# Scatters of the routed rows dealt out singly over the steps of the first pipeline, and six weight transposes moved behind it

**Profiler page.** The page is one execution under the profiler, slowest core; times in us unless marked ns, Lnnn a source line. Parts: engine busy times, 40 slices in busy tenths (PEclk is TensorE's granted clock), DMA queues, the critical chain, the costliest instruction groups (busy, mean ns, idle before and its releaser), DMA issues.

```text
span 1735.0 us, 51613 instructions
## 1 busy us (share of the span) xinstructions
PE 1546.6 (89%) x20165; PEld 1261.6 (73%) x20165; DVE 1184.8 (68%) x3036; ACT 985.2 (57%) x1983; POOL 710.9 (41%) x605
## 2 busy tenths in 40 slices
PE   5999999998299999938889999999999999999965
PEld 3777777776289999936667777777877778777743
DVE  5787888865432222236568988888888887878765
ACT  3887777763144444414445666656666566666654
POOL 2335666764511111145544544445445453333300
PEclk9999999986599999969889999999999999999986
DMA  9999930000187777510000000000000000000000
GB/s 291 395 387 380 373 113 23 29 29 23 58 275 234 226 229 232 174 43 24 23 21 17 18 19 21 23 20 20 24 20 23 21 20 14 11 12 17 7 9 17
DMA packets 95622, 169.86 MB, mean 98 GB/s; under 512 B 11984, under 2 KB 43728, under 8 KB 95152
## 3 DMA queue, kind: packets, MB, share of 16 engines
q1 hardware_dynamic: 82800, 140.35, 24.8%
q0 software_dynamic: 11600, 26.10, 4.8%
q10 hardware_dynamic: 1008, 0.40, 0.1%
HBM read 75.71 MB, written 91.10 MB: 96 GB/s over the span
## 4 chain that ended last, share of the span: by engine, by line
PE 26%; DVE 11%; issue 10%; ACT 8%; POOL 1%; another core or an unknown queue 1%; DMA 0%; ACTq 0%; DVEq 0%
PE L1psM L1176 6%; PE L1psY L1127 3%; PE L1psY L1119 3%; PE L1psY L1134 3%; PE L1psT L1168 2%; ACT L1PT L1289 2%; PE L1psS L1145 2%; DVE L1am L1535 2%; ACT L1hc L1306 1%; PE L1psT L1154 1%; PE L1psF L1193 1%; DVE L1hs L1530 1%; PE L1psF L1201 1%; ACT L1KT L1268 1%; ACT L1OT L1294 1%
## 5 line engine op out<-in xcount | busy, mean ns | idle before, releaser
L1606 POOL TENSOR_TENSOR L1sc<-L1sc,L1rden 128x1024 f32<-128x1024 f32 x64 | 138.6, 2165 | 282.5 <-DVE L1rden L1497 282.4
L916 ACT ACTIVATE GhT<-GpsH,Gwx 128x256 f32<-128x256 f32 x284 | 118.6, 470 | 152.5 <-PE GpsH L890 151.0
L790 POOL TENSOR_TENSOR L0sc<-L0sc,L0top 128x1024 f32<-128x1024 f32 x64 | 121.6, 1900 | 171.9 <-DVE L0top L548 171.7
L1601 POOL TENSOR_TENSOR L1sc<-L1sc,L1top 128x1024 f32<-128x1024 f32 x64 | 121.8, 1904 | 164.2 <-DVE L1top L1488 164.2
L1318 ACT ACTIVATE L1z<-L1psF,L1nround,L1scl 128x512 f32<-128x512 f32 x51 | 39.6, 777 | 233.6 <-DVE L1scl L1543 233.6
L932 DVE TENSOR_TENSOR Gyg<-GpsY,Gwx 128x256 f32<-128x256 f32 x71 | 30.1, 424 | 194.5 <-PE GpsY L898 194.5
L1127 PEld LDWEIGHTS L1psY<-L1xnT,L1WQ 128*128 128x128 f32 x1024 | 132.6, 197 | 32.9 <-issue 17.7
L1176 PE MATMUL L1psM<-L1WO,L1OT 128*128 128x128 f32 x1024 | 129.4, 279 | 30.2 <-DVE X L1549 30.2
L1119 PE MATMUL L1psY<-L1cx,L1WK 128*128 128x128 f32 x1024 | 139.9, 281 | 12.0 <-DMA L1cx<-in_ctxT 12.0
L1127 PE MATMUL L1psY<-L1xnT,L1WQ 128*128 128x128 f32 x1024 | 146.5, 288 | 1.7 <-ACT L1xnT L1263 1.3
L1176 PEld LDWEIGHTS L1psM<-L1WO,L1OT 128*128 128x128 f32 x1024 | 119.2, 192 | 36.0 <-issue 34.8
(11 more groups left out here) (248 smaller groups left out, 3799.9 us busy)
## 6 DMA issues: line engine op xcount, KB each, us to landing
Gwx<-in_experts SPq DMA_DIRECT2D x71, 579.0 KB, 4.1
rows_in<-L0zero SPq DMA_DIRECT2D x1, 33792.0 KB, 93.3
rows_out<-L0zero SPq DMA_DIRECT2D x1, 33792.0 KB
Gxg<-rows_in SPq DMA_DIRECT2D x71, 128.0 KB, 3.6
rows_out<-Gyg POOLq DMA_DIRECT2D x71, 128.0 KB, 3.9
L1cx<-in_ctxT SPq DMA_DIRECT2D x64, 64.0 KB
out<-X SPq DMA_DIRECT2D x64, 64.0 KB, 1.7
L0ctxT<-in_ctxT SPq DMA_DIRECT2D x1, 2560.0 KB, 19.4
```

Of the source, the lines that this page charges most:

```text
L790: nc.gpsimd.tensor_tensor(sc[:, t % 4, :, :], sc[:, t % 4, :, :], top[:, t % 2, :].unsqueeze(2).broadcast_to([P, H, S]), ALU.subtract).the ...
L916: nc.scalar.activation(hT[:, u, m, :], psH[:, u, m, :], ACT.Gelu, bias=wx[:, w, ob1 + m:ob1 + m + 1]).then_inc(s["h_ready"], 1)
L1601: nc.gpsimd.tensor_tensor(sc[:, t % SR, :, :], sc[:, t % SR, :, :], broad(top[:, t % 2, :]), ALU.subtract).then_inc(s["shifted"], 1)
L1606: nc.gpsimd.tensor_tensor(sc[:, t % SR, :, :], sc[:, t % SR, :, :], broad(rden[:, t % 2, :]), ALU.mult).then_inc(s["probs_ready"], 1)
```

**Starting point.**

| what | before |
| --- | --- |
| time, median of 3 | 1741.57 us (1741.16 to 1747.0) |
| the profiled execution | 1736.73 us, span 1735.0 us |
| TensorE (PE) busy | 1546.6 us (89%) |
| VectorE, ScalarE, GpSimd busy | 1184.8, 985.2, 710.9 us |
| scatters (L796) | 128, 124.5 us busy on GpSimd |
| shifts (L790) | 64, 121.6 us busy on GpSimd |

**Task.**

```
x = x + tanh(g_xattn[0]) * xattn0(layernorm(x), ctx)          # 16 heads of 8, decay bias
x = x + tanh(g_ffn[0])   * experts(layernorm(x))
      logits = ln(x) @ router_w.T + router_b ; top 2 of 8 ; gates
      expert e: gelu(ln(x) @ W1[e].T + b1) @ W2[e].T + b2
x = x + tanh(g_xattn[1]) * xattn1(layernorm(x), ctx, mask)    # 16 heads of 64
x = x + tanh(g_ffn[1])   * conv_ffn(layernorm(x))
```

**Change tried.**

`sent` holds single scatters (tile, choice) now. Up to step 66 a step sends two (even k) or three (odd k) of those that wait, from step 67 on up to six. `prepared` holds the tiles whose rows VectorE writes in that step, those whose first scatter is sent there. The groups become ready in the same steps as before. All six weight halves are transposed and copied behind the last step.

```diff
-        sent = [[] for _ in range(STEPS)]
-        for r in range(NR):
-            for t in range(FIRST[r], LAST[r] + 1):
-                k = step_of(r, R_SEL) + 1
-                while len(sent[k]) >= (1 if k < 56 else 2) or any(sent[k + 1:]):
-                    k += 1
-                sent[k].append(t)
+        sent, prepared, waiting = [[] for _ in range(STEPS)], [[] for _ in range(STEPS)], []
+        for k in range(STEPS):
+            for r in range(NR):
+                if step_of(r, R_SEL) + 1 == k:
+                    waiting.extend((t, c) for t in range(FIRST[r], LAST[r] + 1) for c in range(2))
+            sent[k] = waiting[:2 + k % 2 if k < NT + LS else 6]
+            waiting = waiting[len(sent[k]):]
+            prepared[k] = [t for t, c in sent[k] if c == 0]
...
-                if 0 <= k - NT - LV - 1 < 6:
-                    turn_weight(k - NT - LV - 1)
+            for n in range(6):
+                turn_weight(n)
...
-                if 0 <= k - NT - LV - 1 < 6:
-                    take_weight(k - NT - LV - 1)
+            for n in range(6):
+                take_weight(n)
...
-                for t in sent[k]:
+                for t in prepared[k]:
                     rows(t)
...
-            def scatter(t):
+            def scatter(t, c):
                 pool.wait_ge(s["xr_ready"], t + 1)
-                for k in range(2):
-                    nc.gpsimd.indirect_dma_start(xs, bass.IndirectOffsetOnAxis(ap=slot[:, t, k:k + 1].bitcast(U32), axis=0),
-                                                 xr[:, t % XR, :], None).then_inc(out[t % XR], 16)
+                nc.gpsimd.indirect_dma_start(xs, bass.IndirectOffsetOnAxis(ap=slot[:, t, c:c + 1].bitcast(U32), axis=0),
+                                             xr[:, t % XR, :], None).then_inc(out[t % XR], 16)
...
-                for t in sent[k]:
-                    scatter(t)
+                for t, c in sent[k]:
+                    scatter(t, c)
```

**Predicted.** The prediction took TensorE to set the first pipeline's pace, about 5.8 us per step. Gains of 13 us from evener scatters and 4 us in the tail made 17 of 1741.6 us: 1724.5 us, range 1716 to 1736.

**Outcome.** Slower: a run takes 0.81% more time than it did.

| | before | after |
| --- | --- | --- |
| time, median | 1742.05 us (26 runs) | 1757.79 us (26 runs) |
| ratio to the kernel before | | 1.0081, 95% interval 1.006 to 1.0103 |
| the profiled execution | 1736.73 us | 1766.91 us |
| step 23 to step 55 (start of the shift to start of the shift) | 188.7 us | 208.2 us |
| of it with TensorE's clock at 1.2 GHz | 6.8 us | 44.4 us |

The kernel became 0.8% slower, about 14 us. The execution that was profiled is one of the slower ones of after, and that of before one of the faster ones, so the traces differ by 30 us. Of these, 4.6 us lie before step 23, where both kernels do the same. The traces show where the time lies; how much it is stands in the ratios. The stretches of the table are read from the timelines, and the time at half clock from the trace's record of the granted clock.

A forecast was written before the change was run, and what follows sets the result against it.

The forecast's parts named there:

- The step that failed: Pipeline steps with three scatters: shift 1.9 us plus 3 x 1.24 is at most 5.6 us on GpSimd, under TensorE's 5.8.
- The strongest other way: Steps 23 to 55: late shifts idle TensorE, its clock falls, 32 steps lose 0.6 us each; about 1748 us, chance 0.05.
- Steps 56 to 66: Where four scatters and a shift took 6.85 us: two or three let ten steps take 58 to 62, gaining 13 us.
- The tail: From step 67 on: six scatters per step and steps without weight transposes bring rows earlier and close gaps, gaining 4 us.
- The transposes: Six weight matrices behind the last step: some 12 us at the low clock, hidden by the backlog of scatters.

**Why the prediction was wrong.**

**The main cause.** The kernel was forecast to gain 17 us (1724.5 us) and lost about 14. The change puts three scatters in a row into a step of the steady part (steps 23 to 55), and that disturbs TensorE, which sets the pace there. In the kernel before, with nothing changed but the scatters of these steps (three and one in turn instead of two and two), the time rose by 2.1% (ratio 1.0212, 1.016 to 1.0263). In the changed kernel, with these steps put back to two scatters and one tile each, the time fell from 0.8% above the kernel before to 0.5% below it (0.9946, 0.9916 to 0.9975).

**The step that failed.** The prediction compared sums: 1.9 us for the shift and three scatters of 1.24 us make 5.6 us, less than a step of 5.8, so the three-scatter steps were priced at nothing. The sum was nearly right (the scatters came every 1.27 us), and GpSimd was fast enough. In steps 24 to 55 of the changed kernel a shift started at most 0.16 us after VectorE's maxima were there, against 0.09 us where GpSimd had been idle. What was missing is that the third scatter in a row reaches TensorE by another way than the pipeline's waits. Where it ends beside the value matmuls (32 small ones in each step), TensorE stops for about half a microsecond, though these matmuls wait for nothing among each other. The second scatter of a step never did this: with its end inside them, the 32 weight loads kept their 0.88 us in all 10 cases at full clock, and with the third's they took 1.19 to 1.82 us in all 7. A fill of 0.97 us on GpSimd in the place of the third scatter left the time alone (ratio to the kernel before 0.9981, 0.994 to 1.0021), so the occupation of GpSimd is not it.

**The clock makes the loss large.** In the profiled executions the steps 23 to 55 took 208.2 us instead of 188.7. TensorE's clock was at 1.2 GHz for 44.4 us of them instead of 6.8. It fell six times, each time 1.3 to 3.3 us after the end of a third scatter, and not once in these steps with the fill in its place. In the kernel before it fell twice in these steps without a third scatter, which makes its 6.8 us. Steps that lie wholly at half clock took 9.6 to 10.6 us instead of 5.8, so each microsecond at half clock loses about 0.4. The 37.6 us more make about 15 to 16 of the 19.5 us, an estimate. The rest is left for the stops themselves. In the longest stretch at half clock among these steps of the changed kernel, the clock stayed low although TensorE had work all the time (busy time by stretch, columns PE, PEld, DVE, ACT, POOL, PEclk, DMA share, GB/s; first the changed kernel, then the same stretch of the kernel before):

```profile
252.00:276.00 24.00, 24.00 (x187) 18.26 (x184) 12.95 (x36) 11.07 (x24) 12.12 (x10) 0.52 0.06 21
```

```profile
252.00:276.00 24.00, 23.48 (x328) 18.39 (x327) 20.78 (x60) 19.04 (x44) 16.31 (x13) 1.00 0.08 26
```

In "TensorE: Matmul & The Clock Gate", section "Part 1: The HAM clock gate", the Trainium skill says that the low clock is the default and that activity releases it. The first half agrees with the falls of the clock behind the stops. By the second, one would expect the clock to come back while TensorE is busy for all of 24.00 us. In the first row it did not, and the row decides.

**The strongest other way.** The prediction named a loss in just these steps, with 0.6 us for each of 32 steps and 1748 us, but by a late shift, and gave it 5%. The place was right, and so was the size per step in the profiled executions (19.5 us over 32 steps are 0.6 each), but by luck, for the mechanism was not the one that was named. The shifts of these steps were late by less than 0.1 us, and with the fill on GpSimd some came 0.64 us after VectorE's maxima and nothing was lost.

**Steps 56 to 66: right in kind, too large.** Four scatters and a shift took 6.85 us, longer than TensorE's step, and two or three were to bring 13 us. With the steady part put back, the stretch from step 55 to 66 took 71.8 and 71.2 us in two kernels, instead of 80.7 and 79.6 in the kernel before and in the one with only the transposes moved. That is 8 to 9 us. Only six of these steps sent four scatters before, about 1 us too long each. The larger part of what the stretch took over 5.8 us per step came with the clock, at half for 27.3 us (about 11 us at 0.4 each, an estimate). There are three-scatter steps in the new order too, and 17.1 us still ran at half clock. In the changed kernel itself even this gain is absent from its profile (79.9 us, 37.5 at half clock).

**The tail: wrong in sign.** Six scatters per step and freed steps were to close gaps of 4 us. The stretch from the last shift to the last scatter was 61.8 us, instead of 57.8. With six per step GpSimd only comes sooner to the point where it waits for the next rows: 10.78 us in one piece in the changed kernel. With four per step, the transposes still last and the steps 23 to 55 put back, the stretch was 59.0 us. That the steps 71 to 75 would get shorter without the transposes was wrong as well: from the first scatter of step 71 to that of step 75 it is 12.5 us before (434.50 to 447.00) and 12.4 after (461.78 to 474.18), and the gap of 2.49 us that was to close is one of 2.50 us. GpSimd waits there for rows from VectorE. From the first scatter of step 71 to the end of the last it is 32.9 us in both kernels, so the 4 us were lost between the last shift and step 71. There the kernel before had the full clock for 5.5 us and the changed one for 0.9, and this and the six per step were not parted.

**The transposes: right.** They were expected to take some 12 us and to hide behind the scatters. From the first weight load to the end of the sixth copy they took 12.6 us. The last copy ends at 493.93 us, the last scatter at 494.74. Moved alone they changed nothing that can be measured (ratio 1.0009, 0.9974 to 1.0044), though the last copy then ended 1.7 us after the last scatter.

**A smaller cause.** The dealing also makes VectorE write the rows of two tiles in some steps and of none in others. Two and none in turn cost 0.4% in the kernel before (1.0039, 1.0007 to 1.007). The changed kernel's rows are less uneven than that, and what they cost in it is not shown.

**Left open.** By which way a third indirect DMA in a row holds up TensorE is not known. The traces show when, not why. Nor do they show whether a third scatter set apart from the other two in the same step would do it. Nor is it known why the clock stays low for 20 us and more under full load in some places and comes back quickly in others.

**What to carry to other kernels.**

Spread indirect DMAs evenly over the steps of a pipeline that TensorE paces, and do not put a third one in a row just because GpSimd has room for it: three and one in turn instead of two and two cost 2.1% here. The budget of the issuing engine is not the only one. When a step's engine shares look the same, compare the number of matmuls and the granted clock in the same stretch: here 845 against 962 at equal busy time pointed to the loss. Part a change that helps in one stretch and hurts in another before judging it: with the earlier steps put back, the later stretch gained 8 to 9 us, which the changed kernel had lost again.

**What was unexpected of the hardware.**

- A third indirect DMA in a row (each 0.96 us, every 1.27 us) stopped TensorE's matmuls for 0.49 and 0.56 us in the two steps shown, from about 0.2 us after its own end. Wherever one ended inside the value matmuls at full clock, in the changed kernel and in the kernel before with three and one in turn, the weight loads came back 0.63 to 0.81 us after that end. A second one that ended inside the same matmuls never held them up, and neither did a fill of 0.97 us.
- TensorE stayed at 1.2 GHz for 24 us of uninterrupted work. Steps wholly at this clock took 9.6 to 10.6 us instead of 5.8.
- The kernel's time goes with this clock. Among the runs of the changed kernel the mean granted clock was 0.942 in the shortest, with 1741.50 us, and 0.927 in the profiled one, with 1766.91 us.
